# Rotary attention with probabilities turned in one transpose, blocks placed by ScalarE, two heads to a strip

**Profile.** How to read it: one execution, slowest core, us unless ns; L and a number is a source line. 1 busy time by engine, 2 the same in 40 slices (tenths; PEclk the granted TensorE clock), 3 DMA queues, 4 the chain that set the end, 5 groups by cost and what they waited for, 6 DMA issues and landing times. The chain is left out here.

```text
span 1156.4 us, 25326 instructions; the slowest of 8 cores (1139.4 to 1156.4 us)
## 1 busy us (share of the span) xinstructions
PE 884.0 (76%) x10092; PEld 738.2 (64%) x10092; DVE 726.1 (63%) x1995; ACT 430.3 (37%) x1032; POOL 282.4 (24%) x310
## 2 busy tenths in 40 slices
PE   5579968379993877878877999977596788955448
PEld 2346758269992565656655799956465778935437
DVE  4648865623432899957996499857656952137753
ACT  2346862124441234432212644423158733230012
POOL 1333442032204844430001144412302510000000
PEclk9778999569997988988986999978698977975559
DMA  6250002631212650000000000000000043000000
GB/s 145 80 171 3 3 3 78 218 50 49 52 26 53 170 186 3 3 1 1 1 1 0 2 2 1 2 1 0 1 1 1 1 148 125 1 2 4 4 1 7
DMA packets 23236, 46.26 MB, mean 40 GB/s; under 512 B 10558, under 2 KB 17904, under 8 KB 22320
## 3 DMA queue, kind: packets, MB, share of 16 engines
q1 hardware_dynamic: 21248, 40.05, 11.6%
q0 software_dynamic: 1872, 4.59, 2.1%
HBM read 39.29 MB, written 5.34 MB: 39 GB/s over the span
## 5 line engine op out<-in xcount | busy, mean ns | idle before, releaser
L653 ACT ACTIVATE f_hidden<-psum,f_slot_w 128x128 f32<-128x128 f32 x138 | 38.3, 376 | 35.9 <-PE psum L612 33.0
L623 PE MATMUL psum<-f_slot_w,f_hidden 128*128 128x192 f32 x276 | 51.0, 335 | 0.7 <-issue 0.7
L679 DVE TENSOR_TENSOR f_y<-psum,f0b_w 128x192 f32<-128x192 f32 x23 | 8.2, 357 | 65.4 <-PE psum L623 65.4
L623 PEld LDWEIGHTS psum<-f_slot_w,f_hidden 128*128 128x128 f32 x276 | 44.2, 190 | 3.6 <-issue 0.9
L580 POOL DMA_INDIRECT f_x_sorted<-normed_x,f_holder x23 | 24.3, 1055 | 86.5 <-PE psum L599 51.6
L857 DVE BATCH_NORM_STATS2 bn_stats<-residual 128x6 f32<-128x192 f32 x100 | 35.9, 360 | 11.8 <-POOL residual L1149 8.8
L348 PE MATMUL psum<-f_xt,f_w 128*128 128x256 f32 x168 | 42.6, 404 | 0.5 <-PEq L1047 0.5
L2876 PE MATMUL psum<-a_w,a_weighed_t 128*128 128x192 f32 x160 | 32.1, 353 | 13.9 <-ACT a_weighed_t L2928 13.9
L1767 POOL TENSOR_TENSOR a_ku<-a_kernel,a_u_scale 128x768 f32<-128x768 f32 x1 | 1.5, 1478 | 160.2 <-DVE a_top L1743 160.2
L1389 PE MATMUL psum<-f_xt,f_wqk 128*128 128x128 f32 (+1 forms) x256 | 37.4, 297 | 3.9 <-DVE f_probs_blocks L1507 3.9
L1198 PE MATMUL psum<-a_w,a_xt 128*128 128x384 f32 (+1 forms) x128 | 39.5, 457 | 0.9 <-DVE a_by_sin L1310 0.9
(11 more groups left out here) (523 smaller groups left out, 2568.9 us busy)
## 6 DMA issues: line engine op xcount, KB each, us to landing
f0b_w<-in_f0b_w SPq DMA_DIRECT2D x1, 5376.0 KB, 19.9
f0a_w<-in_f0a_w SPq DMA_DIRECT2D x1, 4632.0 KB, 17.7
f_w<-in_f_w SPq DMA_DIRECT2D x1, 4096.0 KB
tok_x<-in_tok_x SPq DMA_DIRECT2D x4, 896.0 KB, 13.4
f2late_w<-in_f2late_w SPq DMA_DIRECT2D x1, 3072.0 KB, 13.2
routed_y<-f_y SPq DMA_DIRECT2D x23, 96.0 KB, 1.6
normed_x<-f_xn SPq DMA_DIRECT2D x16, 96.0 KB, 1.7
f_w<-in_f_w SPq DMA_DIRECT2D x1, 1280.0 KB, 18.3
```

Source lines behind the costliest of these rows:

```text
L623: last = pe.matmul(ps[:, Y_BANK, 0:D], hid[:, s % 2, f * P:(f + 1) * P], w2s[:, s % RING, f, :], start=(f == 0), stop=(f == NF - 1))
L653: act.activation(hid[:, s % 2, f * P:(f + 1) * P], ps[:, HIDDEN_BANK + f, 0:P], ACT.Gelu, bias=own1[:, s % RING, SLOT_W1 - NF + f:SLOT_W1 ...
```

**Old kernel.**

| what | value |
| --- | --- |
| median of three runs | 1163.54 us |
| the profiled execution | 1158.36 us, span of its slowest core 1156.4 us |
| TensorE matmul / weight load busy | 884.0 us (76%) / 738.2 us (64%) |
| VectorE busy | 726.1 us (63%) |
| ScalarE busy | 430.3 us (37%) |
| GpSimd busy | 282.4 us (24%) |

**Reference program.**

```python
def _L1_attn_ref(x, qkv_w, qkv_b, proj_w, proj_b):
    B, S, H = x.shape
    qkv = (x @ qkv_w.T + qkv_b).reshape(B, S, 3, NUM_HEADS, HEAD_DIM)
    q, k, v = (qkv[:, :, 0], qkv[:, :, 1], qkv[:, :, 2])
    q = _rope(q).transpose(0, 2, 1, 3)
    k = _rope(k).transpose(0, 2, 1, 3)
    v = v.transpose(0, 2, 1, 3)
    scores = jnp.einsum('bhqd,bhkd->bhqk', q, k) / math.sqrt(HEAD_DIM)
    weights = jax.nn.softmax(scores, axis=-1)
    context = jnp.einsum('bhqk,bhkd->bhqd', weights, v)
    context = context.transpose(0, 2, 1, 3).reshape(B, S, H)
    return context @ proj_w.T + proj_b
...
h = h + _L1_attn_ref(_layernorm(h, axis=-1), L1_attn_qkv_w, L1_attn_qkv_b, L1_attn_proj_w, L1_attn_proj_b)
```

**Modification.** VectorE turns the probabilities of a tile in one transpose of all 128 partitions into a new buffer. ScalarE copies four blocks of it onto the diagonal of the matrix. The values of two heads are laid out in the two halves of 32 columns, zero elsewhere, and the two products are summed into one strip of PSUM, so that twelve heads fill one and a half strips of 128 rows instead of three. The outputs are copied in two pieces, a row of ones for the bias is set once, and the projection sums two products.

```diff
--- before.py
+++ after.py
@@ -1109,10 +1109,10 @@
         XN, XT = sb("xn", [P, 2, D]), sb("xt", [P, 2, NC, P])
         by_cos, by_sin = sb("by_cos", [P, 2, 2 * D]), sb("by_sin", [P, 2, 2 * D])
         QK, QKT = sb("qk", [P, 2 * HEADS, HP]), sb("qk_t", [P, 2, 2 * HEADS, HP])
-        PB = sb("probs_blocks", [P, 2, HEADS, P])
+        PB, PT = sb("probs_blocks", [P, 2, HEADS, P]), sb("probs_turned", [P, 2, HEADS, 32])
         V, SC = sb("v", [P, 5, HEADS, HP]), sb("scores", [P, 3, HEADS, 32])
         top, total = sb("top", [P, HEADS]), sb("total", [P, 2, HEADS])
-        OT = sb("o_t", [P, 2, 3, P])
+        OT = sb("o_t", [P, 2, 2, P])
         norm = GroupNorm(k, "a")
         taken = [k.landing(f"rows_taken{n}") for n in range(4)]
         rows_added = k.count("a_rows_added")
@@ -1122,9 +1122,11 @@
         rotated, qkt_ready = k.count("a_rotated"), k.count("a_qkt_ready")
         scores_in, shifted, exped = k.count("a_scores_in"), k.count("a_shifted"), k.count("a_exped")
         inverse_ready, divided = k.count("a_inverse_ready"), k.count("a_divided")
-        probs_ready, pv_in = k.count("a_probs_ready"), k.count("a_pv_in")
+        probs_turned, probs_ready, pv_in = k.count("a_probs_turned"), k.count("a_probs_ready"), k.count("a_pv_in")
         ot_ready, out_in, added = k.count("a_ot_ready"), k.count("a_out_in"), k.count("a_added")
         heads = lambda x: x.rearrange("p (h d) -> p h d", d=16)
+
+        own_half = lambda x: x.rearrange("p (g four) d -> p g (four d)", four=2).rearrange("p g (n d) -> p g n d", d=16)[:, :, 0:4:3, :]
         with nc.Block() as block:
             @block.sync
             def _(sp):
@@ -1151,10 +1153,7 @@
                 for t in range(4):
                     take(t)
                 pool.memset(QK[:, :, :], 0.0)
-                pool.memset(V[:, :, 1:HEADS, 16:HP], 0.0)
-                pool.memset(V[:, :, 0, 17:HP], 0.0)
-
-                pool.memset(V[:, :, 0, 16:17], 1.0).then_inc(zeros_ready.sem, 1)
+                pool.memset(V[:, :, :, :], 0.0).then_inc(zeros_ready.sem, 1)
 
                 pool.wait_ge(zeros_ready.sem, zeros_ready.after(1))
 
@@ -1214,22 +1213,26 @@
                     pe.wait_ge(v_ready.sem, v_ready.after(t + 1))
                     if t >= 1:
                         pe.wait_ge(ot_ready.sem, ot_ready.after(t))
-                    for h in range(HEADS):
-                        g, j = h // 4, h % 4
-                        last = pe.matmul(ps[32 * j:32 * j + 32, 4, g * P:(g + 1) * P], V[:, t % 5, h, :], PB[:, t % 2, h, :], start=True, stop=True)
+                    for half in range(2):
+                        for j in range(4):
+                            for e in range(2):
+                                h = 8 * half + 2 * j + e
+                                if h < HEADS:
+                                    last = pe.matmul(ps[32 * j:32 * j + 32, 4, half * P:(half + 1) * P], V[:, t % 5, h, :], PB[:, t % 2, h, :],
+                                                     start=(e == 0), stop=(e == 1))
                     last.then_inc(pv_in.sem, 1)
 
                 def project(t):
                     pe.wait_ge(ot_ready.sem, ot_ready.after(t + 1))
                     if t >= 1:
                         pe.wait_ge(added.sem, added.after(t))
-                    for g in range(3):
-                        last = pe.matmul(ps[:, 6, 0:D], OT[:, t % 2, g, :], w["wo"][:, g, :], start=(g == 0), stop=(g == 2))
+                    for g in range(2):
+                        last = pe.matmul(ps[:, 6, 0:D], OT[:, t % 2, g, :], w["wo"][:, g, :], start=(g == 0), stop=(g == 1))
                     last.then_inc(out_in.sem, 1)
 
                 k.arrived(pe, "a1")
                 pe.wait_ge(zeros_ready.sem, zeros_ready.after(1))
-                pe.wait_ge(fixed_ready.sem, fixed_ready.after(1))
+                pe.wait_ge(fixed_ready.sem, fixed_ready.after(2))
                 in_stages(k, (10, scores), (7, turn), (19, lambda t: then.turn(pe, t)), (8, qkv), (13, project),
                           (20, lambda t: then.values(pe, t)), (12, values))
 
@@ -1239,7 +1242,17 @@
                     act.wait_ge(qkv_in.sem, qkv_in.after(t + 1))
                     if t >= 5:
                         act.wait_ge(pv_in.sem, pv_in.after(t - 4))
-                    act.copy(V[:, t % 5, :, 0:16], heads(ps[:, 2, 0:D])).then_inc(v_ready.sem, 1)
+                    act.copy(own_half(V[:, t % 5, :, :]), ps[:, 2, 0:D].rearrange("p (g two d) -> p g two d", two=2, d=16)).then_inc(v_ready.sem, 1)
+
+                def place(t):
+
+                    act.wait_ge(probs_turned.sem, probs_turned.after(t + 1))
+                    if t >= 2:
+                        act.wait_ge(pv_in.sem, pv_in.after(t - 1))
+                    for b in range(B):
+                        rows = slice(32 * b, 32 * b + 32)
+                        last = act.copy(PB[rows, t % 2, :, rows], PT[rows, t % 2, :, :])
+                    last.then_inc(probs_ready.sem, 1)
 
                 def exps(t):
                     act.wait_ge(shifted.sem, shifted.after(t + 1))
@@ -1255,20 +1268,23 @@
                     act.wait_ge(pv_in.sem, pv_in.after(t + 1))
                     if t >= 2:
                         act.wait_ge(out_in.sem, out_in.after(t - 1))
-                    act.copy(OT[:, t % 2, :, :], ps[:, 4, 0:3 * P]).then_inc(ot_ready.sem, 1)
+                    act.copy(OT[:, t % 2, 0, :], ps[:, 4, 0:P])
+                    act.copy(OT[0:64, t % 2, 1, :], ps[0:64, 4, P:2 * P]).then_inc(ot_ready.sem, 1)
 
 
                 act.wait_ge(zeros_ready.sem, zeros_ready.after(1))
-                act.wait_ge(fixed_ready.sem, fixed_ready.after(1))
-                in_stages(k, (7, spread_x), (19, lambda t: then.spread(act, t)), (8, values), (10, exps),
+                act.wait_ge(fixed_ready.sem, fixed_ready.after(2))
+                in_stages(k, (7, spread_x), (12, place), (19, lambda t: then.spread(act, t)), (8, values), (10, exps),
                           (20, lambda t: then.keep(act, t)), (12, spread_out), (2, by_fours(lambda g: norm.root(act, g))),
                           (13, by_fours(lambda g: then.norm.root(act, g))))
 
             @block.vector
             def _(dve):
                 dve.memset(XT[C:P, :, :, :], 1.0)
-                dve.memset(PB[:, :, :, :], 0.0).then_inc(fixed_ready.sem, 1)
+                dve.memset(PB[:, :, :, :], 0.0)
+                dve.memset(OT[64:P, :, 1, :], 0.0).then_inc(fixed_ready.sem, 1)
                 dve.wait_ge(fixed_ready.sem, fixed_ready.after(1))
+                dve.memset(OT[64:65, :, 1, :], 1.0).then_inc(fixed_ready.sem, 1)
                 k.arrived(dve, "a1")
                 k.dve.start()
 
@@ -1282,17 +1298,15 @@
                 def turn_probs(t):
                     dve.wait_ge(divided.sem, divided.after(t + 1))
                     if t >= 2:
-                        dve.wait_ge(pv_in.sem, pv_in.after(t - 1))
-                    for b in range(B):
-                        rows = slice(32 * b, 32 * b + 32)
-                        last = dve.transpose(PB[rows, t % 2, :, rows], SC[rows, t % 3, :, :])
-                    last.then_inc(probs_ready.sem, 1)
+                        dve.wait_ge(probs_ready.sem, probs_ready.after(t - 1))
+                    by_rows = lambda x: x.rearrange("p h n -> p (h n)")
+                    dve.transpose(by_rows(PT[:, t % 2, :, :]), by_rows(SC[:, t % 3, :, :])).then_inc(probs_turned.sem, 1)
 
                 def shift(t):
                     dve.wait_ge(scores_in.sem, scores_in.after(t + 1))
                     if t >= 3:
 
-                        dve.wait_ge(probs_ready.sem, probs_ready.after(t - 2))
+                        dve.wait_ge(probs_turned.sem, probs_turned.after(t - 2))
                     s = ps[:, 3, 0:HEADS * 32].rearrange("p (h m) -> p h m", m=32)
                     k.dve(dve, dve.tensor_reduce(top[:, :], s, AX.X, ALU.max))
                     dve.tensor_tensor(SC[:, t % 3, :, :], s, top[:, :].unsqueeze(2).broadcast_to([P, HEADS, 32]), ALU.subtract).then_inc(shifted.sem, 1)
@@ -1340,9 +1354,9 @@
         for s in taken:
             s.passed(16 * T // 4)
         zeros_ready.passed(1)
-        fixed_ready.passed(1)
+        fixed_ready.passed(2)
         for s in (xn_ready, x_turned, xt_ready, qkv_in, v_ready, turned_in, rotated, qkt_ready, scores_in, shifted, exped,
-                  inverse_ready, divided, probs_ready, pv_in, ot_ready, out_in, added, rows_added):
+                  inverse_ready, divided, probs_turned, probs_ready, pv_in, ot_ready, out_in, added, rows_added):
             s.passed(k.T)
...
@@ -3136,6 +3150,13 @@
     return np.stack([by_chunk(w[e], None if bias is None else bias[e]) for e in range(w.shape[0])], 1)
 
 
+def by_rows(w):
+
+    a = np.zeros((2 * P, w.shape[1]), np.float32)
+    a[:w.shape[0]] = w
+    return a.reshape(2, P, w.shape[1]).transpose(1, 0, 2)
+
+
 def head_rows(w, bias=None):
 
     n = w.shape[1]
@@ -3172,7 +3193,7 @@
```

(2 more changed lines are left out.)

**Effect.** Run time went down by 1.5%.

The changed kernel takes 1142.68 us (median; 1140.34 to 1143.99), beside 1161.2 us of the kernel before in the same comparison. The ratio is 0.9849, with a 95% interval of 0.9821 to 0.9877: 1.5% faster, about 17.5 us. Some executions of any kernel fall in a slower state of the chip, as one of the four of the kernel before did (1189.75 us); they count in the medians, but not in the ratios.

A forecast was written before the change was run, and what follows sets the result against it. VectorE bounds the tile at 7.4 us busy, falling to 5.7; with three engines at 5.4 to 5.8 us and a handover more, the tile takes 6.7, 1.0 less. Times 16 that is 16 us: 1145 us, range 1136 to 1159.

The forecast's parts named there:

- VectorE sets the pace: Where the change acts, VectorE was taken as the limit: busy 19.2 of 20 us, 7.4 us a tile.
- The price of one turn: On VectorE, one 128x384 transpose was to cost about 0.56 us, against 2.26 us for four of 32x384.
- The tile from 7.7 to 6.7 us: Time between successive tiles' turns was to fall by 1.0 us; over 16 tiles, 16 us.
- The clock of 0.77: TensorE's granted clock during part of its 14.0 us busy time over 430 to 450 us.
- ScalarE at 5.8 us a tile, one of three equals: ScalarE's 3.8 us plus 1.9 for placing copies and 0.1 for outputs; three engines then at 5.4 to 5.8 us.
- The copies take back a part: ScalarE's placing copies were to reduce VectorE's 1.7 us relief a tile; without copies, 1132 to 1140 us was expected.
- the 27 us: Upper limit of the gain: VectorE loses 1.7 us a tile over 16 tiles; not all was to come through.
- TensorE near 5.4 us: Projection drops two of six 0.19 us passes, but heads sharing a strip overlap less; TensorE stays near 5.4 us a tile.
- The other stages don't move: Stages other than the one changed were to keep their times.
- The way to slower: Placing copies ahead in ScalarE's order, with table loads: 8.2 us a tile, about 1170 us; slower by over 2%: 0.03.

The follow-up runs named there:

- the layout alone: Changed kernel with four 32x384 transposes on VectorE again and no placing copies; paired heads, two-piece output copies and two-product projection stay: 1153.84 us, ratio 0.9939.

**Why the prediction was right in the sum, and where its steps missed.**

**The main cause.** The forecast was 1145 us, by relief of VectorE, and the changed kernel took 1142.68 us (ratio 0.9849, 0.9821 to 0.9877). The cause is the one transpose in place of four. With the turn alone changed, and the layout of the values and the projection as before, the kernel took 1144.08 us against 1160.22, ratio 0.985 (0.9828 to 0.9873): nearly all of it. With the layout alone, the rotary stage kept its length, 143.5 us against 144.2, and 15 tiles took 104.2 us against 104.4. Added to the turn, the layout gives nothing that the intervals can tell. Nor is it the new order of waits: with the old steps and waits, but only one of the four blocks of a tile turned (the other three stay zero), the 15 tiles took 91.2 us.

**How near the total came is in part luck.** The stage gave 13.5 us where 16 were forecast, and some 4 us came from layers that were to stay as they were. The forecast also starts from about 1161 us, which it doesn't say: 16 us under the measured 1163.54 would be 1147.5.

**VectorE sets the pace: right.** It was busy for 56.38 of 60 us before. Its transposes of the probabilities fell from 35.6 us over the 16 tiles to 8.4, and the tile from 6.90 us to 5.94 (medians of the cores: 104.4 and 90.0 us from the first to the last product of the scores, less 0.8 us for the last tile's own, over 15).

**The price of one turn: right, a little high.** The forecast took 0.56 us, what a quarter of the partitions had cost; measured were 0.52 us. That the time goes by columns and not by partitions shows in the traces: 0.556 us for 32x384 before, 0.520 for 128x384 and 0.938 for 128x768 after, which makes (938 - 520) / 384 = 1.09 ns a column. The Trainium skill, Vector Engine (DVE) Microarchitecture Reference, section 3.8, The reshape front-end and per-opcode configuration, says that the transpose is pipelined to sustain one element per cycle and lane; the trace agrees in that the time grew with the elements of a lane and not with the number of lanes.

**The tile from 7.7 to 6.7 us: the difference right, both ends 0.8 us too high.** The 7.7 us were read from one pair of successive turns, at 433.12 and 440.81 us, and stand for the longer tiles: VectorE had two rounds of row statistics between them (0.36 and 0.18 us each). The next turn, after one round, came 7.00 us later, and the last two, where the pipeline empties, after 5.15 and 3.29. The clock of 0.77 that the forecast names has no part in it: between the two turns the granted clock was 1.00, and it fell only after 444 us. Over all 15 intervals the tile was 6.90 us, and 5.94 after. The step of 1.0 us came out as 0.96; the 15 tiles are 14.4 us shorter and the stage 13.5, where 16 had been forecast.

**ScalarE at 5.8 us a tile, one of three equals: too high.** The four copies cost 2.07 us where 1.9 had been taken, but the 3.8 us that ScalarE was said to have already came from 20 us with four of the eight table loads (1.28 us each) that fell between 410 and 470 us. Over 60 us ScalarE had 23.47 us before and 48.50 after (81%), which is 4.8 us a tile. That partitions don't matter to it the forecast took from rows of 128 partitions alone; the copies of 32 partitions bore it out, at 509 ns. The Trainium skill, ScalarE: Activation LUTs, section What ACT_TABLE_LOAD costs, gives 186 ns and 0.833 ns an element for an ACTIVATE with immediate scale and bias; for 384 columns that is 506 ns by estimate. The trace is near it with 526 ns for the exponentials of the kernel before and 509 for the placing copies, while a copy of 384 columns out of PSUM took 474.

**The copies take back a part: right, but not in the tile.** With only one of the four blocks turned and no copies at all (the other three stay zero), the kernel took 1139.40 us, and the 15 tiles 91.2 us, as with the copies (90.0). In the running pipeline ScalarE's copies are hidden. They cost at its end: from the last scores to the last product with the values the changed kernel takes 15.2 us, the one without copies 10.1, and the changed kernel with one copy instead of four 11.0. As the kernel before took 15.0, the copies take back there all that the shorter turn gives. On the slowest core TensorE waited up to 1.97 us for the copies, and then had a granted clock of 0.51 over 5 us, while with one copy the clock stayed at 1.00 on that core. In the total the copies' price is some 3 us, and the intervals of the ratios overlap.

**Where the rest of the 27 us went.** Even without copies, 27 us less of VectorE's work shortened the stage by 18.1 us only (144.2 to 126.1). Over 420 to 480 us of that run TensorE was busy for 55.60 of 60 us and VectorE for 51.33: TensorE is the likely next bound. This is read from busy shares, and not shown: no run lightened TensorE with the relief in place. Nor did every tile gain as much: beside the DMA transfers, up to 426 us, the last two tiles took 15.3 us on the core shown (see the last section) and 16.2 on the slowest core of the kernel before, half a microsecond less a tile and not one.

**TensorE near 5.4 us: right.** It was busy for 54.97 of 60 us, 5.4 us a tile. The projection gave 0.33 us (1.14 to 0.81) and the paired heads took 0.23 (0.86 to 1.09). Over the stage the products with the values came to 15.5 us with the turn alone and 18.1 with the layout alone, so the layout made them longer; that two heads on one strip overlap less is the forecast's reason for it, which these times bear out but don't isolate.

**"The other stages don't move": missed.** Behind the rotary stage the profile after has 627.8 us where before had 634.5. The layout alone had 626.3 there and gained 0.6% (0.9917 to 0.9962) that way, its own stage unchanged; one or five clears of an unused buffer ahead of the stage gained nothing (1.0002 and 1.0015). Of the 8.2 us that the layout alone was shorter there, by medians of the cores, 3.9 lie in a stretch that takes about 40.6 or 36.7 us and 2.9 in the last layers, which take about 220 or 217 us; the granted clock differs between cores in both. About 4 us of the 17.5 are therefore not explained by the stage, and why these kernels get the shorter lengths more often stays open.

**The way to slower did not come.** ScalarE's table loads were to stretch a tile to 8.2 us, a figure that no row gives, and the kernel to about 1170. Tiles of 7.6 us exist on the core shown, between 410 and 426 us, but TensorE's longest gaps there are not waits for ScalarE (see the last section).

**What to carry to other kernels.**

Don't split an operation by partitions: a transpose of 384 columns on 32 partitions cost VectorE as much as one on 128 (0.556 and 0.520 us). Moving the four small operations to an engine that was 39% busy paid, although they cost that engine 2.07 us a tile. Ask of work moved to an idle engine two things: does it fit in the tile (here it was hidden), and what does it add to the run-out of the pipeline, where no other tile hides it (here 4 to 5 us). When the relieved engine falls below the next one, count the gain only that far: of 27 us some 18 could be had, and 13.5 came.

**What the runs showed of the hardware that was not expected.**

The same code took one of a few lengths, core by core. In one untouched stretch the lengths go with TensorE's granted clock. Windows of the kernel before, where it took 40.6 us on core 1 and 36.7 us on core 2:

```profile
754.20:764.20 10.00, 7.41 (x42) 6.45 (x40) 6.89 (x26) 2.45 (x6) 2.23 (x3) 0.76 0.00 0
764.20:774.20 10.00, 8.65 (x32) 7.67 (x33) 1.73 (x8) 1.38 (x3) 1.04 (x1) 0.56 0.00 0
```

```profile
755.30:765.30 10.00, 7.41 (x43) 6.44 (x42) 7.05 (x27) 2.55 (x6) 2.21 (x3) 0.83 0.00 0
765.30:775.30 10.00, 6.51 (x36) 4.94 (x34) 3.59 (x12) 4.13 (x6) 1.56 (x2) 1.00 0.01 2
```

Both had a stretch with TensorE busy for 7.41 us of 10; on core 1 the clock then stood at 0.56, mostly the lower of its two levels (1.2 GHz), and on core 2 at 1.00, the higher one (2.4 GHz). TensorE's busy time over the whole stretch was 30.22 and 26.32 us, while that of VectorE was the same, 23.38. The three kernels that keep the old turn and the old layout had 40 us or more there on 18 of 24 cores, the other five on 15 of 40.

A second untouched stretch took 46.7 us on all cores before, and 39.0 us on three of eight cores after the change. This is not TensorE's clock, which stood at 1.00 in both but for the first 10 us. One addition on VectorE, which reads two buffers, took 1.73 us in most tiles of the long version and 0.76 in most of the short one. In the long version a multiplication on GpSimd runs beside it, in the short one it comes behind it. Cores 1 and 0 of the changed kernel:

```profile
887.06 1.14 POOL L3051 TENSOR_TENSOR a_weighed<-a_x,a_rg 128x576 f32<-128x576 f32 x1
887.09 1.73 DVE L3008 TENSOR_TENSOR a_x<-a_x,a_ebt 128x576 f32<-128x576 f32 x1
```

```profile
889.47 0.76 DVE L3008 TENSOR_TENSOR a_x<-a_x,a_ebt 128x576 f32<-128x576 f32 x1
...
890.24 1.15 POOL L3051 TENSOR_TENSOR a_weighed<-a_x,a_rg 128x576 f32<-128x576 f32 x1
```

That the two hold each other up is read from this order in time; no run moved one of them. Steps of 4 to 8 us, in code that nobody touched, are as large as many changes. They are why the stage was compared on eight cores and not the total alone.

While the weights of the next layers come in, TensorE stood still, and the profile names nothing that it waited for ("issue"). Timeline of TensorE in the changed kernel, and the window:

```profile
411.42 1.02 PE L1207 MATMUL psum<-a_qk_t 32*32 32x32 f32 x96 [2.64 <-issue]
...
418.56 0.64 PE L1221 MATMUL psum<-a_probs_blocks,a_v 128*32 128x128 f32 x8 [2.58 <-issue]
```

```profile
410.00:420.00 10.00, 6.00 (x230) 4.73 (x230) 7.58 (x19) 5.69 (x12) 6.10 (x7) 1.00 1.02 323
```

The second gap lies in the middle of one tile's 24 passes, with nothing to wait for in the program. The DMA engines are busy throughout (share 1.02, 323 GB/s), and the two tiles there take 7.6 us each where those after 426 us take about 6. The kernel before has such gaps there too (3.13 and 2.16 us, within the products of one tile). In each of these four gaps, or within 0.2 us ahead of it, the DMA view has a packet of a queue that it calls "instruction" (0.02 MB, at 416.2 us for the second gap); between 428 and 442 us such packets come too, with the other transfers over, and no gap of this size is there. That the transfers delay the loading of TensorE's instructions fits this, but it is a guess; no run tried it.
